# DVE's half of the later evictions placed behind the max passes, in the second and fourth attention

## What was changed

In each step that has one, DVE's `stacked` for the later projection of the step before stands right behind the two max passes, ahead of `copy_turned` and `normalize`; before it stood behind both. Nothing else changes.

```diff
@@ in attention(), block.vector
                     if p < 2 * pairs:
                         add_bias(2 * p)
                         add_bias(2 * p + 1)
+                    if p - 1 in LATER_AT:
+                        stacked(t, 1, *LATER_AT[p - 1])
                     if p >= 2:
                         copy_turned(p - 2)
                     c, k = divmod(p - per - 2, per)
@@
                         for g, keys in EARLIER[4 + 2 * p:6 + 2 * p]:
                             stacked(t, 0, g, keys)
-                    if p - 1 in LATER_AT:
-                        stacked(t, 1, *LATER_AT[p - 1])
                     if p == 1:
                         ready_spread(t, 1)
```

## What the kernel has to compute

```python
x = x + _L0_xattn_ref(...); x = x + _L0_ffn_ref(...)
x = x + _L1_xattn_ref(_layernorm(x), ctx_1024, ctx_1024, mask, Wq, Wk, Wv, Wo, bo)   # touched
x = x + _L1_ffn_ref(...); x = x + _L2_xattn_ref(...); x = x + _L2_ffn_ref(...)
x = x + _L3_xattn_ref(_layernorm(x), ctx_1024, ctx_1024, ...)                        # touched
x = x + _L3_ffn_ref(...)

def _L1_xattn_ref(query, key, value, mask, Wq, Wk, Wv, Wo, bo):   # _L3 the same, with biases
    q, k, v = _split_heads(query @ Wq.T), _split_heads(key @ Wk.T), _split_heads(value @ Wv.T)
    scores = jnp.where(mask, jnp.einsum('bhqd,bhkd->bhqk', q, k) / jnp.sqrt(8.), -jnp.inf)
    out = jnp.einsum('bhqk,bhkd->bhqd', jax.nn.softmax(scores, axis=-1), v)
    return out.transpose(0, 2, 1, 3).reshape(...) @ Wo.T + bo
```

## Baseline

| | before |
|---|---|
| time, median of 3 | 1256.06 us (1255.78 to 1257.5) |
| profiled execution, its own time / span | 1251.4 / 1249.7 us |
| TensorE (PE) busy | 1067.4 us, 85% |
| VectorE (DVE) busy | 774.6 us, 62% |
| ScalarE (ACT) busy | 696.8 us, 56% |
| GpSimd (POOL) busy | 106.0 us, 8% |
| mean granted TensorE clock | 0.946 |

### Profiler output for the unedited kernel

One profiled execution on the slowest core, in us unless ns is written; L12 is line 12 of the kernel. 1 busy time (PEld: TensorE's weight loads), 2 busy tenths in 40 slices (PEclk: granted clock), 3 DMA queues, 4 the chain that ended last, 5 costly groups with the idle time before them and its releaser, 6 DMA issues. The chain is left out here.

```text
span 1249.7 us, 27425 instructions
## 1 busy us (share of the span) xinstructions
PE 1067.4 (85%) x10504; PEld 793.1 (63%) x10504; DVE 774.6 (62%) x2418; ACT 696.8 (56%) x1402; POOL 106.0 (8%) x181
## 2 busy tenths in 40 slices
PE   3989999997877897888959899999978779968888
PEld 1567577874455894456926665778745558934578
DVE  3586488558865436795235864875587754368932
ACT  1566377338763445784415663763487634457843
POOL 2000000101011201000000000001110112010000
PEclk9999999998897997799979999999988989978999
DMA  5500000013000003001040000000120000030010
GB/s 143 146 2 2 1 2 3 1 46 92 2 2 1 1 1 102 1 2 52 5 120 1 2 2 1 2 2 1 61 76 2 2 1 1 1 102 2 2 52 9
DMA packets 36340, 32.68 MB, mean 26 GB/s; under 512 B 6295, under 2 KB 28526, under 8 KB 36078
## 3 DMA queue, kind: packets, MB, share of 16 engines
q1 hardware_dynamic: 36206, 30.88, 8.5%
HBM read 30.35 MB, written 0.52 MB: 25 GB/s over the span
## 5 line engine op out<-in xcount | busy, mean ns | idle before, releaser
L1081 ACT ACTIVATE prob<-prob,negmax 128x512 f32<-128x512 f32 x256 | 171.5, 722 | 1.1
L921 PEld LDWEIGHTS ps<-big,keysT 128*128 128x128 f32 x1184 | 144.6, 192 | 8.2 <-DVE keysT L1648 4.4
L921 PE MATMUL ps<-big,keysT 128*128 128x128 f32 x1184 | 146.6, 276 | 2.8 <-DVE keysT L1648 2.7
L1338 DVE CUSTOM_DVE_ANT_0 prob<-ps,bias 128x768 f32<-128x768 f32 x128 | 121.3, 952 | 42.5 <-PE ps L648 42.2
L1417 DVE CUSTOM_DVE_ANT_0 prob<-ps,bias 128x512 f32<-128x512 f32 x192 | 124.6, 686 | 35.2 <-PE ps L733 33.5
L1212 ACT ACTIVATE keysT<-ps,bup_f 128x256 f32<-128x256 f32 x244 | 102.2, 478 | 57.3 <-PE ps L897 57.0
L1030 ACT ACTIVATE prob<-prob,negmax 128x768 f32<-128x768 f32 x128 | 120.0, 937 | 13.1 <-DVE negmax L1338 7.2
L897 PE MATMUL ps<-xnT,big 128*128 128x256 f32 x448 | 107.3, 384 | 5.0 <-ACT keysT L1212 5.0
L1658 DVE SCALAR_TENSOR_TENSOR tok<-ps,comb,tok 128x128 f32<-128x128 f32 x192 | 57.5, 344 | 81.5 <-PE ps L921 78.9
L749 PEld LDWEIGHTS ps<-ident,prob 64*128 64x128 f32 x2048 | 94.6, 151 | 17.3 <-issue 12.8
L648 PE MATMUL ps<-keysT,qm 64*128 64x512 f32 (+1 forms) x512 | 98.8, 502 | 7.5 <-DVE qm L1323 2.9
(11 more groups left out here) (190 smaller groups left out, 1596.3 us busy)
## 6 DMA issues: line engine op xcount, KB each, us to landing
big<-in_L_ffn_We_dram SPq DMA_DIRECT2D x4, 1024.0 KB, 7.4
big<-in_L_ffn_W_dram SPq DMA_DIRECT2D x4, 1024.0 KB, 7.8
big<-in_L_ffn_We_dram SPq DMA_DIRECT2D x16, 128.0 KB, 5.3
big<-in_L_ffn_rw_dram SPq DMA_DIRECT2D x2, 1024.0 KB, 5.5
big<-in_L_ffn_sw_dram SPq DMA_DIRECT2D x4, 512.0 KB, 8.4
tok<-in_ctx_dram SPq DMA_DIRECT2D x6, 256.0 KB, 3.2
ctxT<-in_ctxT_dram SPq DMA_DIRECT2D x6, 256.0 KB, 3.8
wkv<-in_L_xattn_Wkv_dram SPq DMA_DIRECT2D x1, 1024.0 KB, 7.3
```

Of the source, the lines that this page charges most:

```text
L921: m = mm(ps[:, 4 + n % 2, P * k:P * k + P], hT[:, u % 8 // 2, u % 2, P * k:P * k + P], w, start=(c == 0), stop=(c == nch - 1))
L1081: f(p, p, ACT.Exp, bias=negmax[:, u % 32:u % 32 + 1], scale=-1.0).then_inc(s[t + "_exped"], 1)
L1338: v.tensor_tensor_reduce(out=prob[:, u % 4, 0:nk], in0=sc, in1=bias0[:], scale=-scale, scalar=NEVER, op0=ALU.add, op1=ALU.min, accum_out=n ...
```

## Forecast, written ahead of the run

TensorE's wait for DVE's eviction of the shared PSUM bank was taken to bound the changed attentions; 1256.1 - 10.6 (waits less copy charge) - 9 (clock) = 1236.5 us, range 1228 to 1247.

## Measured

New time over old: 0.9829, so faster.

| | before | after |
|---|---|---|
| time, median | 1255.92 us (1255.48 to 1257.5, 4 runs) | 1235.75 us (1230.83 to 1236.65, 4 runs) |
| ratio to before | | 0.9829 (0.9801 to 0.9857) |
| profiled execution, its own time / span | 1251.4 / 1249.7 us | 1230.83 / 1229.1 us |
| mean granted TensorE clock | 0.946 | 0.958 |

What follows compares the result with a forecast made beforehand.

Steps and rivals of the forecast that it cites:

- wait term: TensorE's waits before later projections following each other: DVE's eviction starting earlier saves twelve times 0.95 us, 11.4 us.
- charge for the later copy: Step 5 of each attention: the copy, now later, can delay the value matmuls about 0.2 us, four times, 0.8 us.
- clock term: Half-speed TensorE stretches after the long waits: they cost 12 us in all, three quarters of it, 9 us, is gained.
- way to no gain: ScalarE's half lands after DVE's max passes in most steps, DVE stands still before its copy: 1256 or 1265 us.

## Review

### Why the prediction was right

The main cause of the measured gain of 20.2 us (1255.92 to 1235.75 us) is that twelve waits of TensorE, three in each run of the two attentions, became 11.3 us shorter together (19.8 to 8.5 us); about half of the gain is the clock that the long waits cost afterwards. The prediction was 1236.5 us: 10.6 us less by the waits, with a charge for a later copy taken off, and 9 us less by the clock.

A "piece" below is the stretch of an attention's pipeline that holds its three waits, from step 9 to step 20. There are four in an execution, for the second and the fourth attention in two rounds.

- **Which wait bounds the stage.** The prediction said that only the three steps matter in which one later projection follows another, because TensorE then stands still until DVE has freed their common bank. Moving the eviction in those three steps alone took 1233.31 us; moving it in the five others alone took 1253.64 us, beside 1254.48 us for the kernel before. With the new order and the long waits put back the kernel took 1253.53 us.
- **The size of the wait term.** Predicted were twelve times 0.95 us, 11.4 us. TensorE's idle time at the place fell from 19.8 to 8.5 us, by 11.3 us. The pieces can be compared at full clock: with the old waits kept and filled with products that nobody reads, so that the clock stayed at 1.00, the four took 116.56 us; with the new waits they take 105.31 us. That is 11.25 us. The whole of it came through, because DVE had 1.16 us of idle time ahead of its next max pass in step 9, of which 0.18 us is left.
- **The charge for the later copy.** Predicted was 0.2 us for step 5, whose copy now comes second and is needed by the next value matmuls, 0.8 us over the four pipelines. In the second attention's first round in the changed kernel's trace these matmuls start at 295.21 us and the next scores at 296.58 us:

```profile
295.21 1.07 PE L776 MATMUL ps<-probT_heads,vals 128*32 128x256 f32 x16
296.21 0.44 PE L562 MATMUL ps<-ident,nrm 128*128 128x128 f32 x2
296.58 0.50 PE L733 MATMUL ps<-kst,qst_m 64*128 64x512 f32 x2
```

  In the kernel before they were at 294.95 and 296.44 us, in a trace that ran 0.08 us earlier at the scores ahead of them (294.02 and 294.10 us):

```profile
294.95 1.07 PE L776 MATMUL ps<-probT_heads,vals 128*32 128x256 f32 x16
...
296.44 0.50 PE L733 MATMUL ps<-kst,qst_m 64*128 64x512 f32 x2
```

  So the value matmuls come 0.18 us later, as foreseen, but only 0.06 us of it reaches the next scores: TensorE idled there anyway. In the other round it is 0.07 us. In the fourth attention these matmuls run at the lower clock and start no later (1.57 or 1.58 us behind the scores ahead of them, before and after). The charge was some 0.1 us and not 0.8 us.
- **The clock term.** Predicted was that the half-speed stretches behind the twelve long waits cost about 1 us each, 12 us, and that three quarters, 9 us, would come back. All of them went from the pieces: granted clock 0.84, 0.84, 0.84 and 0.94 before, 1.00 in all four after. Filling the old wait with idle products, so that its length stayed and only TensorE's idleness went, brought 11.1 us in the pieces (127.65 to 116.56 us); the time was 1245.16 us beside 1254.48 us, 9.3 us less. This term was therefore 2 us too small in the pieces of the profiled executions. The pieces at 0.84 took 3.2 to 3.4 us longer than filled ones, the piece at 0.94 took 1.1 us longer, so where all three waits cost the clock the price was about 1.1 us a wait, nearly as predicted; what fell short is the three quarters, as all of it came back. TensorE's clock has two levels in these traces, 1.00 (2.4 GHz) and 0.50 (1.2 GHz). The Trainium skill, "TensorE: Matmul & The Clock Gate", section "What's actually happening", says that the lower level is the default and that activity releases it; on activity the trace agrees, as products that nobody reads kept the clock at 1.00 through a wait of the same length.
- **What balanced it.** The pieces gained 22.3 us and the span 20.6 us. Between the third piece and the fourth the profiled execution of the changed kernel is 2.57 us longer than that of before, at a lower granted clock; before, then after:

```profile
957.66:1133.37 175.71, 144.50 (x1250) 112.45 (x1247) 102.42 (x378) 95.79 (x192) 25.70 (x34) 0.92 0.06 19
```

```profile
938.19:1116.47 178.28, 148.25 (x1249) 115.48 (x1247) 102.49 (x378) 95.79 (x192) 25.69 (x34) 0.89 0.06 19
```

  Of these 2.57 us, 2.3 us lie between step 29 of the second attention and the first eviction of the fourth (128.94 us before, 131.23 us after), where the code is untouched. That the change brings this loss is not shown. The stretch differs by more between two kernels that both have the long waits: it took 175.63 us at a clock of 0.92 with those waits put back into the new order, and 182.08 us at 0.86 with the eviction moved in the five other steps only. The prediction had no such term. That its sum came within 1 us is in part luck: the wait was right, the charge for the copy 0.7 us too high and the clock term 2 us too low, and 1.7 us were lost elsewhere.
- **The way to no gain.** Feared was that ScalarE's half would land after DVE's max passes, so that DVE would stand still ahead of its copy. It does not: the only idle time ahead of DVE's half that waited for ScalarE is, in us and times, for the second and the fourth attention after the change

```profile
  ACT kst L1150: 4.3, 4
...
  ACT kst L1148: 8.0, 6
```

  and it was 4.4 and 8.0 us before, in the evictions at the start of each attention, which were not moved. In step 9 the margin is thin, though: ScalarE ended at 302.27 us and DVE began at 302.30 us.

### What to carry to other kernels

Where an engine does several jobs one after the other in a step, look for the one whose result another engine waits for in the same step, and put it first as soon as its input is there; jobs whose consumers come a step or two later can follow. Count only the steps in which the wait is real: here 12 of the 32 moved evictions held the whole gain. A wait of TensorE has to be priced with the clock of the matmuls behind it, which here was as much again as the wait (11.1 us beside 11.25 us).

### What the hardware showed that was not expected

- The same long waits do not always cost the clock. With the eviction moved only in the five steps in which TensorE does not wait for it, so that all twelve waits kept their length, one profiled execution had granted clocks of 0.80, 0.94, 1.00 and 0.84 in the four pieces, and 33.49, 30.49, 28.96 and 32.53 us for them.
- The times of the unchanged kernel spread from 1248.55 to 1258.85 us over 25 runs. Those of the changed one spread from 1230.83 to 1236.65 us over 4, and the fastest had the highest mean granted clock (0.958) and the two slowest the lowest (0.951 and 0.952).
- Idle times of 0.56 to 1.03 us ahead of the later projections left the clock at 1.00 in all four pieces of the changed kernel.
